# The normed attention layer as one unrolled program, the next pair's preparation between this pair's attention steps

### What does this kernel compute?

```python
def _L1_attn_ref(x, ln_w, ln_b, qkv_w, qkv_b, out_w, out_b):
...
    mu = jnp.mean(x, axis=-1, keepdims=True)
    var = jnp.mean(jnp.square(x - mu), axis=-1, keepdims=True)
    h = (x - mu) / jnp.sqrt(var + EPS_LN) * ln_w + ln_b
    qkv = h @ qkv_w.T + qkv_b
...
    q = q / jnp.maximum(jnp.linalg.norm(q, axis=-1, keepdims=True), EPS_NORM)
    k = k / jnp.maximum(jnp.linalg.norm(k, axis=-1, keepdims=True), EPS_NORM)
    scale = HEAD_DIM ** 0.5
    attn = jnp.einsum('bhqd,bhkd->bhqk', q, k) * scale
    attn = jax.nn.softmax(attn, axis=-1)
    out = jnp.einsum('bhqk,bhkd->bhqd', attn, v)
    out = jnp.transpose(out, (0, 2, 1, 3)).reshape(B, N, D)
    return x + out @ out_w.T + out_b
...
    x = x + _L1_attn_ref(_layernorm(x, axis=-1), L1_attn_ln_w, L1_attn_ln_b, L1_attn_qkv_w, L1_attn_qkv_b, L1_attn_out_w, L1_attn_out_b)
```

### What was edited?

The layer gets a function of its own, `normed`, without a hardware loop. All engines walk through 16 slots without attention for the first pair's preparation and then 64 slots, one per attention step, and 5 more. In slot s of a pair stands one attention step of this pair and one piece of the next pair's preparation. Queries, keys, values and residual have two buffers each. The preparation uses two PSUM banks: bank 7 for the query and key products, their transposes and the output product, bank 6 for the value products and the row sums. GpSimd takes over half of the inner norm's rows and half of the scaling; two of the four groups of transposes of a pair stand in the first two slots of its own attention. There is one barrier at the end.

```diff
+def normed(k, layer):
+
+    nc, L, W = k.nc, ATTN[layer], k.W
+    A = L.at
+    NB = NPAIR * L.NS
+    FIRST, SLOTS = -L.NS, NB + 5
...
+    FOUR = (0, 2, 1, 3)
+    V_SLOT = (8, 9, 12, 13)
...
+    def slot(g):
+
+        w, s = g // L.NS + 1, g % L.NS
+        return (w, s) if w < NPAIR else (None, s)
+
+    def behind(g):
+
+        w, s = g // L.NS, g % L.NS
+        return (w, s) if 0 <= w < NPAIR else (None, s)
...
+            for w in range(NPAIR):
+                pool.wait_ge(k.root_step, ROOT * (3 * w + 1))
+                if w:
+                    pool.wait_ge(k.hT_ready, 2 * w)
+                for t in (2, 3):
+                    nc.gpsimd.tensor_scalar(h2[:, t, :], k.h[:, t, :], k.mv[:, t, 0:1], k.rstd[:, t:t + 1],
+                                            ALU.subtract, ALU.mult).then_inc(k.h2_pool, 1)
...
+                bias_v(w, 0)
+                bias_v(w, 1)
+                pool.wait_ge(k.root_step, ROOT * (3 * w + 2))
+                for t in (2, 3):
+                    nc.gpsimd.tensor_tensor(
+                        qkn[:, t, :].rearrange("p (j d) -> p j d", d=L.dh), qk[:, t, :].rearrange("p (j d) -> p j d", d=L.dh),
+                        inv[:, 32 * t:32 * (t + 1)].unsqueeze(2).to_broadcast([P, 2 * L.H, L.dh]), ALU.mult
+                    ).then_inc(k.qkn_pool, 1)
+                bias_v(w, 2)
+                bias_v(w, 3)
+
...
+        @block.scalar
+        def _(act):
...
+            for g in range(FIRST, SLOTS):
+                w, s = slot(g)
+                if 0 <= g < NB:
+                    if g >= 2:
+                        act.wait_ge(k.av_ready, g - 1)
+                    for j in range(2):
+                        act.wait_ge(k.scores[j], g + 1)
+                        nc.scalar.activation(k.PT[:, g % 2, j, :], k.ps[:, 2 * (g % 2) + j, :],
+                                             ACT.Exp).then_inc(k.probs_ready, 1)
+                n = ended(g - 2)
+                if n is not None:
...
+                if w is not None:
+                    if s == 5:
+                        act.wait_ge(k.hT_ready, 2 * w + 2)
+                        nc.scalar.activation(k.hT[:, 1, :], k.ps[:, 6, :], ACT.Identity, bias=lnb[:, 1:2],
+                                             scale=lnw[:, 1:2]).then_inc(k.hT_copied_a, 1)
+                    if 8 <= s < 8 + TT:
+                        t = s - 8
+                        act.wait_ge(k.copied_v, TT * w + t + 1)
+                        nc.scalar.activation(sq[:, t, :], qk[:, t, :], ACT.Square).then_inc(k.squared, 1)
+                    if s in V_SLOT:
...
+                        i.then_inc(k.v_copied, 1)
+                    if s == 13:
+                        evacuate_qkT(w, 0)
+                x, s = behind(g)
+                if x is not None and s == 1:
+                    evacuate_qkT(x, 3)
...
+        @block.tensor
+        def _(pe):
+            six, seven, moved = None, None, 0
+
+            def transpose_qk(w, n, seven):
+                if seven:
+                    pe.wait_ge(*seven)
+                if n == 0:
+                    pe.wait_ge(k.qkn_ready, 2 * w + 2)
+                    pe.wait_ge(k.qkn_pool, 2 * w + 2)
+                c = FOUR[n]
+                for t in range(TT):
+                    i = nc.tensor.transpose(k.ps[:, 7, t * P:(t + 1) * P], qkn[:, t, c * P:(c + 1) * P], k.ident[:])
+                i.then_inc(k.prod_ready, 1)
+                return (k.copied_a, 2 * w + n // 3 + 1) if n in (0, 3) else (k.kq_copied_v, 2 * w + n)
+
...
+            for g in range(FIRST, SLOTS):
+                w, s = slot(g)
+                x, sx = behind(g)
+                if 0 <= g < NB:
+                    a, gg = divmod(sx, L.G)
...
+                    if g >= 2:
+                        pe.wait_ge(k.probs_ready, 2 * (g - 1))
...
+                if x is not None and sx < 2:
+                    seven = transpose_qk(x, 2 + sx, seven)
+                if w is None:
+                    continue
+                if s == 5:
+                    if seven:
+                        pe.wait_ge(*seven)
+                    pe.wait_ge(k.h2_ready, 2 * (w + 1))
+                    pe.wait_ge(k.h2_pool, 2 * (w + 1))
+                    if moved:
+                        pe.wait_ge(k.rsum_ready, moved)
+                    if six:
+                        pe.wait_ge(*six)
+                    for c in range(KD):
+                        for t in range(TT):
+                            i = nc.tensor.transpose(k.ps[:, 7 - c, t * P:(t + 1) * P], h2[:, t, c * P:(c + 1) * P], k.ident[:])
+                        i.then_inc(k.hT_ready, 1)
+                    seven, six = (k.hT_copied_v, w + 1), (k.hT_copied_a, w + 1)
+                if 7 <= s < 7 + TT:
+                    t = s - 7
+                    if t == 0:
+                        pe.wait_ge(k.hT_copied_a, w + 1)
+                    pe.wait_ge(*seven)
+                    for m in range(KD):
+                        i = nc.tensor.matmul(k.ps[:, 7, :], k.hT[:, m, t * P:(t + 1) * P], wq[:, m, :],
+                                             start=m == 0, stop=m == KD - 1)
+                    i.then_inc(k.prod_ready, 1)
+                    seven = (k.copied_v, TT * w + t + 1)
+                if s in V_SLOT:
+                    t = V_SLOT.index(s)
+                    pe.wait_ge(*six)
+                    if moved:
+                        pe.wait_ge(k.rsum_ready, moved)
+                    six = (k.v_copied, TT * w + t + 1)
+                    for m in range(KD):
+                        i = nc.tensor.matmul(k.ps[:, 6, 0:D], k.hT[:, m, t * P:(t + 1) * P], wv[:, m, :],
+                                             start=m == 0, stop=m == KD - 1)
+                    i.then_inc(k.prod_ready, 1)
+                if s in (13, 14):
+                    seven = transpose_qk(w, s - 13, seven)
+
+        @block.vector
+        def _(dve):
+            stats, roots = 0, 0
+
+            def outer(w):
+                nonlocal stats, roots
+                dve.wait_ge(k.h2_pool, 2 * w)
+                if w == NPAIR:
+                    dve.wait_ge(k.x_done, 2)
+                for t in range(TT):
+                    norm_stats(k, dve, k.X[:, w % NPAIR, t, :], t)
+                norm_root(k, dve, stats, roots)
+                stats, roots = stats + 2 * TT + 1, roots + ROOT
+                dve.wait_ge(k.res_ready, 2 * w)
+                for t in range(TT):
+                    norm_apply(k, dve, k.X[:, w % NPAIR, t, :], k.h, t)
+
...
+            for g in range(FIRST, SLOTS):
+                w, s = slot(g)
+                x, sx = behind(g)
+                if x is not None and sx == 0:
+                    evacuate_qkT(x, 2)
...
+                if x == NPAIR - 1 and sx == 0:
+                    outer(NPAIR)
+                if w is None:
+                    continue
+                if s == 0 and w:
+                    outer(w)
+                    normed_rows += TT
+                if s == 1:
+                    if w:
+                        dve.wait_ge(k.h_ready, normed_rows)
+                    for t in range(TT):
+                        norm_stats(k, dve, k.h[:, t, :], t)
+                if s == 3:
+                    norm_root(k, dve, stats, roots)
+                    stats, roots = stats + 2 * TT + 1, roots + ROOT
+                    if w:
+                        dve.wait_ge(k.hT_ready, 2 * w)
+                    nc.vector.tensor_scalar(h2[:, 0, :], k.h[:, 0, :], k.mv[:, 0, 0:1], k.rstd[:, 0:1],
+                                            ALU.subtract, ALU.mult).then_inc(k.h2_ready, 1)
+                    nc.vector.tensor_scalar(h2[:, 1, :], k.h[:, 1, :], k.mv[:, 1, 0:1], k.rstd[:, 1:2],
+                                            ALU.subtract, ALU.mult).then_inc(k.h2_ready, 1)
+                if s == 5:
+                    dve.wait_ge(k.hT_ready, 2 * w + 1)
+                    nc.vector.tensor_scalar(k.hT[:, 0, :], k.ps[:, 7, :], lnw[:, 0:1], lnb[:, 0:1],
+                                            ALU.mult, ALU.add).then_inc(k.hT_copied_v, 1)
+                if 7 <= s < 7 + TT:
+                    t = s - 7
+                    dve.wait_ge(k.prod_ready, product(w, "qk", t))
+                    nc.vector.tensor_tensor(qk[:, t, :], k.ps[:, 7, :], k.w(layer, "bqk", A), ALU.add).then_inc(k.copied_v, 1)
+                if 8 <= s < 8 + TT:
+                    t = s - 8
+                    dve.wait_ge(k.squared, TT * w + t + 1)
+                    nc.vector.tensor_reduce(ssq[:, 32 * t:32 * (t + 1)], sq[:, t, :].rearrange("p (j d) -> p j d", d=L.dh),
+                                            AX.X, ALU.add).then_inc(k.summed, 1)
+                if s == 11:
+                    dve.wait_ge(k.summed, (TT + 1) * w + TT)
+                    nc.vector.tensor_scalar(ssq, ssq, 1e-24, None, ALU.max).then_inc(k.summed, 1)
+                    dve.wait_ge(k.summed, (TT + 1) * (w + 1))
+                    if w:
```

(14 more changed lines are left out.)

### Where does the old version spend its time?

The page is one execution under the profiler, slowest core; times in us unless marked ns, Lnnn a source line. Parts: engine busy times, 40 slices in busy tenths (PEclk is TensorE's granted clock), DMA queues, the critical chain, the costliest instruction groups (busy, mean ns, idle before and its releaser), DMA issues. The chain is left out here.

```text
span 3459.5 us, 51997 instructions
## 1 busy us (share of the span) xinstructions
PE 3000.1 (87%) x19084; PEld 1781.7 (52%) x19084; DVE 1721.4 (50%) x4545; ACT 1277.6 (37%) x4364; POOL 915.2 (26%) x775
## 2 busy tenths in 40 slices
PE   7999878888899987879999999898999999944993
PEld 4555554444455554445555555654555555532662
DVE  6666664443545554557765555155444455550002
ACT  4555533222344543336655544100433444400110
POOL 3444411000223331115533333000221233323003
PEclk9899988676999996569999999998999999967997
DMA  1000010000000000010000000500000000041112
GB/s 51 2 7 23 7 66 1 0 0 0 27 7 6 3 16 1 0 47 2 2 7 32 7 7 1 219 0 24 1 1 1 1 7 15 7 194 63 54 56 85
DMA packets 19225, 90.82 MB, mean 26 GB/s; under 512 B 2286, under 2 KB 10701, under 8 KB 15552
## 3 DMA queue, kind: packets, MB, share of 16 engines
q1 hardware_dynamic: 15936, 80.41, 6.0%
q0 software_dynamic: 3072, 7.50, 0.7%
HBM read 74.12 MB, written 14.68 MB: 26 GB/s over the span
## 5 line engine op out<-in xcount | busy, mean ns | idle before, releaser
L565 POOL TENSOR_TENSOR Pb<-Pb,rs 128x256 f32<-128x256 f32 (+1 forms) x343 | 462.3, 1359 | 917.7 <-DVE rs L871 917.7
L867 DVE TENSOR_REDUCE nm<-ps 128x2 f32<-128x512 f32 x768 | 517.8, 675 | 190.9 <-PE ps L719 189.1
L600 ACT ACTIVATE Pb<-ps,nm 128x256 f32<-128x256 f32 (+1 forms) x1028 | 460.5, 458 | 337.2 <-DVE nm L867 270.2
L719 PE MATMUL ps<-work 64*128 64x256 f32 (+3 forms) x3072 | 415.1, 385 | 8.5 <-ACT work L576 4.1
L747 PE MATMUL ps<-PT,work 128*64 128x256 f32 (+3 forms) x3072 | 391.9, 374 | 25.5 <-ACT PT L609 16.1
L565 POOL TENSOR_TENSOR work<-work,rs 128x1024 f32<-128x1024 f32 (+2 forms) x169 | 228.6, 1363 | 410.0 <-DVE rs L871 410.0
L719 PEld LDWEIGHTS ps<-work 64*128 64x128 f32 (+1 forms) x3072 | 265.6, 188 | 110.0 <-issue 89.4
L625 PE MATMUL ps<-hT,arena 128*128 128x512 f32 x544 | 262.6, 628 | 41.6 <-ACT hT L528 38.6
L747 PEld LDWEIGHTS ps<-PT,work 128*64 128x64 f32 (+1 forms) x3072 | 181.5, 125 | 212.7 <-issue 102.9
L600 ACT ACTIVATE work<-ps,nm 128x256 f32<-128x256 f32 (+1 forms) x508 | 227.9, 458 | 149.6 <-DVE nm L867 116.4
L883 DVE COPY PT<-ps 128x512 f32<-128x512 f32 (+1 forms) x384 | 246.9, 643 | 30.9 <-PE ps L764 29.0
(11 more groups left out here) (292 smaller groups left out, 4185.6 us busy)
## 6 DMA issues: line engine op xcount, KB each, us to landing
work<-moe SPq DMA_DIRECT2D x10, 2048.0 KB, 27.5
arena<-moe SPq DMA_DIRECT2D x6, 2048.0 KB, 13.3
cT<-ctxT SPq DMA_DIRECT2D x16, 512.0 KB, 3.5
arena<-w SPq DMA_DIRECT2D x2, 3968.0 KB, 12.0
arena<-w SPq DMA_DIRECT2D x1, 4096.0 KB, 13.6
xb<-work SPq DMA_DIRECT2D x2, 2048.0 KB, 9.1
Pb<-xb SPq DMA_DIRECT2D x8, 512.0 KB, 4.8
arena<-w SPq DMA_DIRECT2D x1, 2048.0 KB, 7.9
```

Of the source, the lines that this page charges most:

```text
L565: i = nc.gpsimd.tensor_tensor(x, x, inv.unsqueeze(3).to_broadcast(list(x.shape)), ALU.mult)
L600: nc.scalar.activation(P_of(g)[:, m, 0:keys], k.ps[:, 2 * (g % 2) + j, q * S:q * S + keys], ACT.Exp, bias=k.nm[:, g % 16, m:m + 1], accum_ ...
L719: i = nc.tensor.matmul(k.ps[:, 2 * (g % 2) + j, q * S:q * S + keys], QT[r, 2 * c + b if L.wide else c, a * S + q * P:a * S + (q + 1) * P], ...
L867: nc.vector.tensor_reduce(k.nm[:, g % 16, 2 * j:2 * j + 2], src, AX.X, ALU.max, negate=True).then_inc(k.negmax_ready, 1)
```

### How fast was the old version?

| what | us |
|---|---|
| median of 3 runs | 3463.23 |
| the profiled execution, its own time | 3461.23 |
| its span, first to last instruction | 3459.5 |
| the normed layer within it, about 506 to 877 us | 371 |
| first pair, 519 to 601 us (from the first product on) | 82 |
| second pair, 601 to 697 us | 96 |
| third pair, 697 to 784 us | 87 |
| fourth pair, 784 to 877 us | 93 |
| mean granted TensorE clock over the whole span | 0.899 |

### What happened to the run time?

New time over old: 0.9736, so faster.

The changed kernel takes 3374.15 us, the median of 4 runs (3362.23 to 3376.92), against 3464.97 us before (the three runs told above and a fourth of 3466.70): a ratio of 0.9736, with a 95% interval of 0.9709 to 0.9762. That is 91 us less. The profiled execution spans 3372.3 us.

What follows compares the result with a forecast made beforehand. Attention is bound by TensorE, 55 us a pair at full clock, 62 with waits. 30 + 186 + 50 = 266 us against 358 saves 92, less 12 for low clock leaves 80: 3,383 us, range 3,355 to 3,418.

Steps and rivals of the forecast that it cites:

- Where the layer's time was: Normed layer: TensorE idles 9.17 us before the transposes during preparation; the clock falls to about 0.50 into the attention behind.
- The floor of a pair: Each pair in the normed layer: TensorE's busy time times clock, 55 us at full clock; VectorE's 39.5 us lies under it.
- The waits in order: TensorE waiting for VectorE's norms ahead of slots 5 and 13 and at two shared banks: about 7 us per pair.
- The first preparation: Preparation of the first pair, from 519 us on: stays exposed, with no attention to cover it, 30 us.
- the serial bank: Products sharing banks in the first preparation: in the slower ending, that preparation grows by it; no separate size given.
- The low clock given back: Attention behind the exposed first preparation: probably at the low clock for part of its length, 12 us back.
- The last attention with its tail: End of the normed layer, after three pairs at 62 us: put at 50 us.
- The other side: In-order waits idle TensorE in every pair, clock stays 0.5, pairs keep 90 us: about 3,485 us; chance of slower 0.03.

### Why was the prediction right?

**The main cause.** The changed kernel is 91 us faster because TensorE now does the next pair's preparation in between this pair's attention steps, so that it idles less, and because it spends less time at the low clock. Of the 90 us by which the layer shrank, 33 are idle time (from 76 to 43 us), and 57 are the same matmuls at a higher clock (busy for 242 us where it had been 299). With the kernel before left as it was, but TensorE's wait for the scaled queries and keys filled with products that nobody reads, the time fell from 3463 to 3409 us: 54 us that are clock alone, with about the same 79 us in the layer without useful matmuls. With the interleaving alone undone, and all else of the change kept, the time went back from 3374 to 3452 us, 60 us of it idle time and 19 clock. Those 78 us hold more than the interleaving of the products, as that order also leaves each pair's norms uncovered, and it kept 38 of the 57 us of clock. Without the norms' three waits (13.2 us each, against 1.9 before, 34 together) some 26 of the 60 us of idle time are left, near the 33, by this estimate. So the idle time filled is the interleaving's; of the clock, 19 us were lost when it was undone, and which other part of the change brings the rest wasn't tested by itself.

**Where the layer's time was.** The prediction said that the preparation leaves TensorE idle, that its clock falls there and stays low in the attention behind it. Right for three of the four pairs before, and seen in the step's own pace: at a clock of 0.50 an attention step took 3.87 us (from scores at 629.24 to scores at 633.12 us of the trace before), at 1.00 it took 2.06 (549.86 to 551.92). The Trainium skill, "TensorE: Matmul & The Clock Gate", Part 1, names the same two levels, 1.2 GHz idle and 2.4 GHz busy; the trace agrees (0.50 and 1.00). The same part says, where it tells of a kernel's warm-up, that for modelling the ramp penalty is below 1% of a typical kernel's span. In this case, where the low clock came back in three of four pairs, keeping it up was worth 54 of 3463 us, 1.6%.

**The floor of a pair.** It was put at 55 us, TensorE's busy time times its clock. In the changed kernel the three pairs that carry a preparation have 56.16 x 0.92, 59.28 x 0.95 and 59.27 x 0.95, which is 52, 56 and 56. That step held.

**The waits in order.** 7 us per pair were added for VectorE's norms and the two shared PSUM banks, so that a pair would cost 62. The three took 58.6, 64.0 and 64.0 us, 187 together, where 186 was said. But the added part is another than was said. TensorE's idle time in them is only 2.4, 4.7 and 4.7 us, about 4 a pair. The in-order waits stand where they were said to, ahead of the transposes in slots 5 and 13, but it is GpSimd's half of the work that they end with, not VectorE's: 2.1 us in each pair for the scaling (3.03 us for two tiles), and 1.4 us in two of them for the inner norm's rows (from 626.7 to 628.1 us; GpSimd's two tiles ended at 627.9). In those two, 1.2 us more lie ahead of an output product, for VectorE's division by the row sums. No wait in these pairs is put down to a shared bank. The rest is clock: 4.5, 3.0 and 3.0 us (busy time times what the clock lacks of 1.00), 10 together.

**The first preparation.** 30 us were said and 31.3 measured, from 519 us to the first scores at 550.27. From the first transposes to the first scores it took 30.6 us, and 31.1 before, so the serial bank did not lengthen it. It starts 4.2 us later (519.67 against 515.52), and that was not foreseen: VectorE's instruction that scales the masks, 0.17 us before, took 3.55 beside GpSimd's memset of 3.52 (both from about 508.95 us) and held back the norm's statistics by 3.3 us, and GpSimd's half of the inner norm's rows ended 2.2 us after VectorE's.

**The low clock given back.** 12 us were added, as the attention behind the uncovered preparation would run at the low clock for part of its length. There it did, for less: the clock was 0.55 from 550.27 to 560 us, which is 4.4 us lost, and 1.00 for the next 95. But another 6 us were lost where the prediction had put nothing, in the second and third pair behind short waits of TensorE. The last attention with its tail took 54 us where 50 was said, with 6 us idle. So 31 + 187 + 54 = 272 us from 519 us on, with all of the low clock in it, where the prediction had 30 + 186 + 50 + 12 = 278. In its terms: the waits were put 9 us too high (21 against 12), the low clock 2 too high (12 against 10), the end 4 and the first preparation 1 too low. That the sum came within 6 us is in part these errors cancelling; that the clock would fall again among interleaved steps it did not have.

**The other side.** The slower ending needed the in-order waits to keep the clock low in every pair. They were too short for that: behind two of the three waits of 2.1 us the clock stood at 0.50 for some 6 us (662 to 668 and 727 to 733), behind the third it stayed at 1.00 (600 to 608).

**What is not explained.** In the kernel before, the sixteen transposes behind the wait of about 9.3 us ran at 0.50 in the first pair and in the second alike. Then the first pair's attention had full clock, and the second's ran 44.6 us at 0.50:

```profile
542.15:545.80 3.65, 3.64 (x16) 3.24 (x16) 1.41 (x2) 1.86 (x3) 0.00 (x0) 0.50 0.00 0
546.58:550.00 3.42, 3.42 (x26) 2.33 (x28) 0.00 (x0) 2.07 (x4) 0.00 (x0) 1.00 0.02 5
619.08:622.70 3.62, 3.62 (x16) 3.24 (x16) 1.41 (x2) 1.86 (x3) 0.00 (x0) 0.50 0.00 0
623.50:668.10 44.60, 44.59 (x176) 21.82 (x176) 6.24 (x11) 12.92 (x24) 0.00 (x0) 0.50 0.00 0
```

With the loop written out, and the same waits, fewer pairs' attention ran low, and the kernel was 23 us faster. With the wait filled as well, that program was no faster than with the wait filled alone (3418 against 3409 us), so writing out is not a gain by itself; part of what a change seems to bring in such a layer is which of the two outcomes the pairs fall into.

When the low clock ended is more regular than when it began. The products of an attention step are 32*128 (scores) and 128*32 (values) in the profile's forms, a quarter of 128*128; once in four steps there are four products of 128*128. TensorE's timeline where the second pair's low stretch ended in the kernel before, and where the first pair's ended in the changed one:

```profile
664.25 2.08 PE L1051 MATMUL ps<-Pb,work 128*128 128x256 f32 x4
666.26 1.93 PE L1077 MATMUL ps<-PT,work 128*32 128x256 f32 x8
668.12 1.48 PE L1042 MATMUL ps<-work 32*128 32x256 f32 x8
669.52 1.06 PE L1077 MATMUL ps<-PT,work 128*32 128x256 f32 x8
...
557.20 1.12 PE L1791 MATMUL ps<-ident,work 128*128 128x128 f32 x4
558.25 1.53 PE L1814 MATMUL ps<-work 32*128 32x256 f32 x8
559.71 1.06 PE L1842 MATMUL ps<-PT,work 128*32 128x256 f32 x8
```

In the kernel before, with the loop written out, and with that and the wait filled, there are seven long low stretches in attention. Each ended in the step that began 3.9 us after such a set of four began, four behind the first set in the stretch (some 23 to 27 us) and three behind the second (44.6 us). A shorter one of 4 us, in the written out program, ended without one. In the changed kernel two groups of a pair's transposes, which are 128*128 too, stand in the first two slots of its own attention. With the interleaving undone they still do, and there each of the four low stretches ended within 10 us, right behind the second group. So the place of these transposes, and not the interleaving, may be what gave back 38 us of clock there. No run moved them alone, so this is not shown.

### What carries over to other kernels?

In a stretch where TensorE bounds the time, split its length into idle and busy, and compare the busy time of the same number of matmuls: what differs is clock. A wait of 9 us was followed by up to 44 us at half rate, which loses about 22 us on top of the wait itself, so that covering the wait with useful work of the next round can be worth three times its length, and at other times only its length. If that work can't be moved, products that nobody reads, paced by the semaphores of the chain that TensorE waits for, gave 54 us for a few lines; in the program with the loop written out two of four pairs still ran low for some 24 us. Undoing one part of a change shows its worth only if the rest stays as it was in both kernels: the order without interleaving also uncovered the norms.

### What was not expected of the hardware?

- The granted clock doesn't follow from the length of the wait before it. After waits of 9.2 to 9.4 us the low clock lasted from the 3.65 us of the transposes (first pair before) to 44.6 us more with TensorE busy throughout (second pair before, 623.5 to 668.1 us). It also fell with TensorE busy: with the loop written out and the wait filled, the transposes and the first scores of the first pair ran at full rate, and the stretch from 542 to 565 us, busy throughout, had a clock of 0.53. With the interleaving undone, TensorE waited 13 us for the transposes and 6.2 us for the scaling in each pair, more than before, and was at full clock within some 10 us of attention each time.
- A wait of 2.13 us was followed by 6 us at 0.50, after 95 us at 1.00.
- VectorE's instruction of 128x2 elements that scales the masks took 3.55 us while GpSimd's memset of 128x4096 ran (3.52 us, from the same moment), and 0.17 us in the kernel before, where no such memset ran beside it. With the interleaving undone it was 3.54 beside 3.52 again.
- GpSimd took 3.03 us for two tiles of the scaling (128x512 each), VectorE 2.16 us for its two at the same time and 1.29 us alone. Splitting the four tiles saved VectorE one pair of them, and GpSimd's two ended last. What they would take if VectorE did all four among attention steps wasn't tried.
